# Sixteen tiles written out, and a mask added to x by four accumulating DMAs instead of sixteen GpSimd additions

## The edit

The loop is gone, and the 16 steps are written out. SBUF no longer holds the spread mask, and SyncE no longer loads it. Four DMAs that GpSimd issues, one for each batch, read the mask row from HBM for all 128 partitions and four tiles and add it to x in SBUF. They are issued ahead of the steps. VectorE waits for the first before the first product is added, and for the other three before the first step.

```diff
-    LOOPED = 2
...
-        mask_sb = sb("mask_sb", [P, B, D], F32)
...
-        mask_loaded = sem("mask_loaded")
...
-        xm_done = sem("xm_done")
+        masked = [sem(f"masked{b}") for b in range(B)]
...
-        def steps(eng, step):
-
-            with eng.Fori(0, LOOPED) as b:
-                for j in range(TB):
-                    step(b, j, None)
-            for b in range(LOOPED, B):
-                for j in range(TB):
-                    step(b, j, TB * b + j)
...
+        def steps(step):
+
+            for n in range(NT):
+                step(n, n // TB, n % TB)
...
-            sp.dma_start(mask_sb[:, :, :],
-                         mask.rearrange("b o s -> o b s").to_broadcast([P, B, D])).then_inc(mask_loaded, 16)
...
-            def add_mask(n, b):
-
-                pool.tensor_tensor(x_sb[:, n, :], x_sb[:, n, :], mask_sb[:, b, :], ALU.add).then_inc(xm_done, 1)
+            def add_mask(b):
+
+                if b == 0:
+                    pool.wait_ge(st_done, NT)
+                    pool.wait_ge(z_done, NT - len(POOL_Z))
+                    pool.wait_ge(z_pool_done, len(POOL_Z))
+                pool.dma_start(x_sb[:, b * TB:(b + 1) * TB, :],
+                               mask[b:b + 1, 0:1, :].to_broadcast([P, TB, D]), accum_op=ALU.add).then_inc(masked[b], 16)
...
             quantise_first(1)
-            pool.wait_ge(mask_loaded, 16)
-            add_mask(0, 0)
+            add_mask(0)
             gate_rest(0)
+            add_mask(1)
             quantise_first(3)
-            add_mask(1, 0)
             gate_rest(1)
-            for n in range(2, TB):
-                if n == TB - 1:
-                    pool.wait_ge(z_done, NT - len(POOL_Z))
-                add_mask(n, 0)
+            add_mask(2)
+            add_mask(3)
...
             quantise_first(LAST_FIRST)
-            add_mask(TB, 1)
...
                 def while_gathering():
-                    if ahead(known, TB + 1):
-                        add_mask(n + TB + 1, b + 1 + (j + 1) // TB)
                     pool.wait_ge(gathered[j], 16 * (b + 1))
...
-                if ahead(known, 2):
-
-                    if known is None:
-                        act.wait_ge(quant_done, tiles_through(n + NFIRST - 2) + 1)
-                    else:
+                if ahead(n, 2):
+
+                    if n >= 2:
                         act.wait_ge(sum_done, n - 1)
...
             def add_product(n):
 
-                dve.wait_ge(xm_done, n + 1)
                 dve.wait_ge(prod_done, n + 1)
...
             dve.wait_ge(deq_done, 1)
+            dve.wait_ge(masked[0], 16)
             add_product(0)
...
             dve.wait_ge(bias_set, 1)
-
-            def step(b, j, known):
-                n = TB * b + j
+            for b in range(1, B):
+                dve.wait_ge(masked[b], 16)
+
+            def step(n, b, j):
```

More of the change, by code:

```diff
@@ L225, in build, with unit_of @@
         LAST_STEP = NT - 7
-        def unit_of(n, known):
-            if known is not None and known > LAST_STEP:
+        def unit_of(n):
+            if n > LAST_STEP:
                 return ()
-            if known is not None and known == LAST_STEP:
+            if n == LAST_STEP:
                 return (("x", NT - 1),)
-            if known is not None and known == LAST_STEP - 1:
+            if n == LAST_STEP - 1:
                 return (("x", NT - 3), ("x", NT - 2))
@@ L245, in x_quantised @@
             return (5, 6, 7, 8, 10)[t] if t < 5 else min(2 * (t + 2), 2 * NT)
[L247 to L252, removed]
         def w_quantised(b):
@@ L258, in build, with last_tile, ahead @@
         block = es.enter_context(nc.Block())
-        def steps(eng, step):
-            with eng.Fori(0, LOOPED) as b:
-                for j in range(TB):
-                    step(b, j, None)
-            for b in range(LOOPED, B):
-                for j in range(TB):
-                    step(b, j, TB * b + j)
[L269 to L274, removed]
+        def steps(step):
+            for n in range(NT):
+                step(n, n // TB, n % TB)
+        def last_tile(n):
+            return n == NT - 1
+        def ahead(n, k):
+            return n + k < NT
         POOL_Z = (2, 3, 6, 7, 8, 9, 10, 11, 12, 13)
@@ L394, in _ @@
             quantise_first(LAST_FIRST)
-            add_mask(TB, 1)
-            def step(b, j, known):
-                n = TB * b + j
+            def step(n, b, j):
                 pool.wait_ge(row_done, n + 1)
-                unit = unit_of(n, known)
+                unit = unit_of(n)
                 if len(unit) == 2:
@@ L411, in while_gathering @@
                 def while_gathering():
-                    if ahead(known, TB + 1):
-                        add_mask(n + TB + 1, b + 1 + (j + 1) // TB)
                     pool.wait_ge(gathered[j], 16 * (b + 1))
                 if unit:
-                    pool.wait_ge(qx_T, n + 2 + (known is not None and known >= LAST_STEP - 1))
-                    quantise(unit, n + NFIRST, (j + NFIRST) % 2, (j + 5 + (known == LAST_STEP)) % 4, while_gathering,
+                    pool.wait_ge(qx_T, n + 2 + (n >= LAST_STEP - 1))
+                    quantise(unit, n + NFIRST, (j + NFIRST) % 2, (j + 5 + (n == LAST_STEP)) % 4, while_gathering,
                              n if len(unit) == 2 else None)
-                elif not last_tile(known):
+                elif not last_tile(n):
                     while_gathering()
-                if last_tile(known):
+                if last_tile(n):
                     return
                 pool.tensor_tensor(x_sb[:, n, :], x_sb[:, n, :], z2[:, j, :], ALU.add).then_inc(sum_done, 1)
-            steps(pool, step)
+            steps(step)
         @block.scalar
@@ L548, in step @@
                     values(unit, (j + NFIRST) % 2)
-                if ahead(known, 4):
+                if ahead(n, 4):
                     copy_qxT(n + 4, j % 2)
-                if ahead(known, 2):
-                    if known is None:
-                        act.wait_ge(quant_done, tiles_through(n + NFIRST - 2) + 1)
-                    else:
+                if ahead(n, 2):
+                    if n >= 2:
                         act.wait_ge(sum_done, n - 1)
                     layernorm2(n + 2, (j + 2) % 4, j % 2)
-                if ahead(known, 2):
+                if ahead(n, 2):
                     leading(n + 2, j % 2)
-                if ahead(known, 3):
+                if ahead(n, 3):
                     root2(n + 3, (j + 3) % 2)
-            steps(act, step)
+            steps(step)
         @block.vector
@@ L872, in _, with step @@
             dve.wait_ge(bias_set, 1)
-            def step(b, j, known):
-                n = TB * b + j
+            for b in range(1, B):
+                dve.wait_ge(masked[b], 16)
+            def step(n, b, j):
                 par, slot = j % 2, (j + NFIRST) % 2
-                unit = unit_of(n, known)
+                unit = unit_of(n)
                 wait_scores = lambda: dve.wait_ge(scores_done, n + 1)
-                head = COLS[-1][0] if last_tile(known) else 0
+                head = COLS[-1][0] if last_tile(n) else 0
                 wait_top = lambda: dve.wait_ge(top_done, n + 1)
@@ L917, in step @@
                     shifts(n + NFIRST, slot, 1, wait_stats)
-                elif ahead(known, 3):
+                elif ahead(n, 3):
                     wait_stats()
-                if ahead(known, 3):
+                if ahead(n, 3):
                     variance2(1 - par)
-                if ahead(known, 2):
+                if ahead(n, 2):
                     rest(n + 2, par)
-                if ahead(known, 3):
+                if ahead(n, 3):
                     epsilon2(n + 3, 1 - par)
-                if last_tile(known):
+                if last_tile(n):
                     dve.wait_ge(gathered[j], 16 * (b + 1))
@@ L930, in step @@
                                           ALU.add).then_inc(last_sum_done, 1)
-            steps(dve, step)
+            steps(step)
         @block.tensor
@@ L1001, in _, with step @@
             pe.wait_ge(wlo_pool_done, POOL_GATES)
-            def step(b, j, known):
-                n = TB * b + j
+            def step(n, b, j):
                 pe.wait_ge(lo_done, n + 1)
                 for c, (lo, hi) in enumerate(COLS):
[L1008 to L1011, removed]
+                    if c == 1 and ahead(n, 3):
+                        transpose_qx(n + 3, (j + 3) % 4, x_quantised(n + 3))
+                    if c == NC - 1 and ahead(n, 1):
+                        if ahead(n, 3):
                             pe.wait_ge(qxT_done, n + 4)
@@ L1014, in step @@
                     last = score(j % 2, j % 2, lo, hi)
-                    if last_tile(known) and c == NC - 2:
+                    if last_tile(n) and c == NC - 2:
                         last.then_inc(head_done, 1)
                 last.then_inc(scores_done, 1)
-                if ahead(known, 3):
```

(3 more changed lines are left out.)

## The computation

```python
x_dq = fp8_quant_dequant(layernorm(x))          # one scale for the whole tensor
w_dq = fp8_quant_dequant(ctx)
x = x + (x_dq @ w_dq + mask)                    # the mask has one row of 512 per batch
scores = layernorm(x) @ gate_w.T + gate_b
max_idx = argmax(scores, axis=-1)
replacement = vector_pool[min(max_idx, 1249), 16]
x = x + where(max_idx == 1250, layernorm(x), replacement)
```

## The kernel as it stood

| | |
|---|---|
| time, median of 3 runs | 210.96 us (210.78 to 211.09) |
| the profiled execution: its own time, its span | 210.31 us, 208.5 us |
| VectorE (DVE) busy | 176.3 us, 85% of the span |
| TensorE (PE) busy | 144.0 us, 69% |
| GpSimd (POOL) busy | 125.3 us, 60% |
| ScalarE (ACT) busy | 73.9 us, 35% |
| mask additions, L359 on POOL | 16, 20.9 us in all |
| gather issues, L406 on POOL | 16, mean 1178 ns, 3.6 us from issue to landing |
| VectorE in the chain that ended last | 56% of the span |

### Its profile

How to read it: one execution, slowest core, us unless ns; L and a number is a source line. 1 busy time by engine, 2 the same in 40 slices (tenths; PEclk the granted TensorE clock), 3 DMA queues, 4 the chain that set the end, 5 groups by cost and what they waited for, 6 DMA issues and landing times.

```text
span 208.5 us, 2687 instructions
## 1 busy us (share of the span) xinstructions
PE 144.0 (69%) x801; PEld 81.4 (39%) x811; DVE 176.3 (85%) x388; ACT 73.9 (35%) x115; POOL 125.3 (60%) x112
## 2 busy tenths in 40 slices
PE   0000004435569996789899898988989999999910
PEld 0000004334233643354564545635446466455500
DVE  2799998999978999999999899999999966964551
ACT  2300607575636632434434344343423223112000
POOL 1200215888495398978879788797887662241440
PEclk9999999957556999999999999999999999999995
DMA  6999998000000000111311113111122122113123
GB/s 228 356 386 394 387 367 304 5 0 0 0 0 3 0 0 2 53 53 50 101 50 50 50 50 101 50 50 50 53 101 66 70 70 83 68 50 104 58 93 101
DMA packets 9560, 21.15 MB, mean 101 GB/s; under 512 B 747, under 2 KB 1003, under 8 KB 9422
## 3 DMA queue, kind: packets, MB, share of 16 engines
q1 hardware_dynamic: 8270, 16.84, 22.2%
q0 software_dynamic: 1280, 4.19, 6.7%
HBM read 16.83 MB, written 4.19 MB: 101 GB/s over the span
## 4 chain that ended last, share of the span: by engine, by line
DVE 56%; PE 21%; issue 10%; DMA 5%; ACT 4%; DVEq 1%; POOL 1%; SPq 0%; POOLq 0%
DVE magic L572 8%; DVE val L587 8%; DVE idx L903 7%; PE scores L959 6%; PE scores L961 6%; PE scores L960 6%; DVE cmax L681 4%; DVE magic L580 4%; DMA ctx_sb<-in_ctx 4%; DVE x_sb L600 4%; DVE mv_stats L608 3%; DVE stats L758 3%; DVE cmax L769 3%; DVE z2lo L643 2%; PE prod L946 2%
## 5 line engine op out<-in xcount | busy, mean ns | idle before, releaser
L959 PE MATMUL scores<-whi,z2lo 128*128 128x512 f16 (+1 forms) x192 | 65.9, 343 | 6.3 <-DVE z2lo L643 6.3
L960 PE MATMUL scores<-wlo,z2hi 128*128 128x512 f16 (+1 forms) x192 | 65.8, 343 | 0.0
L961 PE MATMUL scores<-whi,z2hi 128*128 128x512 f16 (+1 forms) x192 | 65.6, 342 | 0.0
L959 PEld LDWEIGHTS scores<-whi,z2lo 128*128 128x128 f16 x192 | 18.8, 98 | 25.0 <-DVE z2lo L643 12.5
L406 POOL DMA_INDIRECT z<-in_L_ffn_vector_pool,pool_row x16 | 18.9, 1178 | 13.8 <-DVE pool_row L907 12.2
L424 POOL TENSOR_TENSOR x_sb<-x_sb,z 128x512 f32 (+1 forms) x15 | 19.0, 1266 | 11.8 <-DMA z<-in_L_ffn_vector_pool,pool_row 11.8
L974 PE MATMUL prod<-ident,spread 128*128 128x128 f32 x2 | 0.9, 460 | 34.7 <-DVE spread L693 34.7
L961 PEld LDWEIGHTS scores<-whi,z2hi 128*128 128x128 f16 x192 | 18.8, 98 | 15.6 <-issue 0.6
L960 PEld LDWEIGHTS scores<-wlo,z2hi 128*128 128x128 f16 x192 | 18.8, 98 | 12.6 <-issue 0.3
L367 POOL TENSOR_SCALAR z_sb<-x_sb,small 128x512 f32<-128x512 f32 x10 | 7.6, 767 | 26.3 <-DVE small L672 26.3
L903 DVE FIND_INDEX8 idx<-top,sums 128x8 uint32<-128x1251 f32 x16 | 23.3, 1455 | 0.0
(11 more groups left out here) (86 smaller groups left out, 227.6 us busy)
## 6 DMA issues: line engine op xcount, KB each, us to landing
ctx_sb<-in_ctx SPq DMA_DIRECT2D x4, 1024.0 KB, 13.4
out<-x_sb SPq DMA_DIRECT2D x15, 256.0 KB, 2.0
x_sb<-in_x SPq DMA_DIRECT2D x3, 1024.0 KB, 14.2
gate_sb<-in_L_ffn_gate_w SPq DMA_DIRECT2D x1, 1280.0 KB, 15.6
x_sb<-in_x SPq DMA_DIRECT2D x2, 512.0 KB, 3.7
gate_sb<-in_L_ffn_gate_w SPq DMA_DIRECT2D x1, 1024.0 KB, 14.4
mask_sb<-in_mask_Bx1xS_ff SPq DMA_DIRECT2D x1, 1024.0 KB, 13.2
gb<-in_L_ffn_gate_b SPq DMA_DIRECT2D x1, 625.5 KB, 14.1
```

The costliest lines, as they stand in the source:

```text
L959: pe.matmul(dst, z2lo[:, par, k, :], whi[:, k, lo:hi], start=k == 0, stop=False)
L960: pe.matmul(dst, z2hi[:, par, k, :], wlo[:, k, lo:hi], start=False, stop=False)
L961: last = pe.matmul(dst, z2hi[:, par, k, :], whi[:, k, lo:hi], start=False, stop=k == KT - 1)
```

## On the chip

Change in run time: +0.65%.

| | before | after |
|---|---|---|
| time, median of 8 runs | 210.62 us (209.82 to 211.09) | 211.80 us (211.08 to 213.25) |
| ratio, 95% interval | | 1.0065 (1.0037 to 1.0094) |
| the profiled execution: its own time, its span | 210.31 us, 208.5 us | 213.25 us, 211.5 us |
| POOL busy | 125.3 us | 111.2 us |
| DVE busy | 176.3 us | 176.5 us |

The change makes the kernel 0.65% slower, about 1.4 us; faster was forecast. The profiled execution after the change is the longest of its eight, so the two spans differ by more than the medians. About 1.3 us of that is in the loads: VectorE started on the first piece of ctx at 9.55 us before and at 10.83 us after, and from there to the scale of x both traces take the same 36.1 us.

A forecast was written before the change was run, and what follows sets the result against it. The prediction took GpSimd's chain, in a ring with VectorE, to set each step's pace. Gains of 0.5 + 0.9 + 1.3 = 2.7 us off 210.96 gave about 208.3 us, range 204.5 to 214.

The forecast's parts named there:

- In a steady step the addition lies in the shadow of the gather: Stage of tiles: GpSimd still waits 0.23 us for gathered rows after the addition; removal gains 0 to 0.1 us a step, 0.5 in all.
- The first step gains 0.9 us: First step: the addition holds GpSimd from 79.95 to 81.66 with VectorE's magics behind it; removing it gains 0.9 us.
- Ahead of the steps the addition holds a VectorE operation; 1.3 us gained there: Before the tiles: the addition at 47.45 holds a 1.27 us VectorE operation, and GpSimd's next work moves too; gain 1.3 us.
- The first DMA lands in 6 to 8 us, just in time: Ahead of the tiles: a 1 MB accumulating transfer takes 6 to 8 us; the first must land before about 56 us.
- Four transfers are issued where GpSimd waits anyway, at about 1.2 us each: On GpSimd: four transfer issues, about 1.2 us each by the gather's issue, fall where it waits anyway.
- Writing out gives nothing, as both kinds of step have the same period: Eight looped tiles: writing them out gives nothing, since looped and written-out steps have the same period.
- The strongest way to slower: transfers of 10 us or more, one behind the other: First tiles wait for all four serial accumulating transfers, 10 us or more each; time about 217 us; chance of slower overall 0.24.

## Looking back

### Why the prediction was wrong

The kernel became 0.65% slower because the first accumulating DMA costs about 2 us on the path ahead of the steps, more than the 1.8 us that all sixteen additions had cost, and because writing out the steps costs about 1 us more. The prediction's sum had gains alone, 2.7 us, and put both of these at nothing. With the first DMA alone left out, the changed kernel took 209.87 us instead of 211.80, a ratio of 0.9968 to the kernel before. With the loop put back and the four DMAs kept it took 210.75 us, a ratio of 1.0013. In the traces the account closes: the additions give back 1.8 us, the first DMA takes 2.4 us, the other three nothing, the written-out steps 1.1 us, together +1.7 us (the medians say +1.2 us, the ratio +1.4 us).

- *In a steady step the addition lies in the shadow of the gather.* Right, more so than forecast: 0.5 us in all was given to it, and with the four DMAs in place and the loop kept the fourteen steps behind the first took 112.29 us against 112.30 before the change. The addition's time became a longer wait for the gather.
- *The first step gains 0.9 us.* Right: from the first index search to the second it went from 9.48 to 8.57 us.
- *Ahead of the steps the addition holds a VectorE operation; 1.3 us gained there.* This step failed, with the sign: from the operation that makes the scale of x, ahead of the steps, to the first index search it grew by 1.5 us, from 32.12 to 33.63. The addition had held VectorE's magics (the operation that makes the rounding constants of the quantising), but it had also kept GpSimd's next work, a 2.6 us piece of the split gate, back until the magics were nearly through. The DMA's issue, which the sum took as free, takes GpSimd 1.5 us, as long as the addition (1.48 us), and the magics then wait for the issue and the gate piece: 4.07 us instead of 1.27. With the mask left out altogether the stretch is only 0.9 us shorter than with the additions, so not even that gives 1.3 us.
  The Trainium skill says it in "SBUF — State Buffer", "Who interferes with whom": GpSimd and some VectorE operations share a pair of ports, the one that issues first holds it for its whole instruction, and the other is blocked. The trace before agrees: the addition began ahead of the magics, and they ended 0.15 us behind it. The trace after agrees in part: the magics, begun during the DMA's issue, ended 0.29 us behind the gate piece, though the gate piece began 0.68 us after them.
- *The first DMA lands in 6 to 8 us, just in time.* This step failed too: it landed 10.9 us after its issue, the four in 10.3 to 14.6 us, and the addition of the first product waited 1.25 us. The estimate came from a plain load; the accumulating transfers moved 159 GB/s with the DMA engines full, the loads 350. With that wait alone taken away (the DMA sent to dead tiles) the kernel took 211.10 us, ratio 1.0023; so the issue and the landing share the price, in the traces 1.6 and 0.8 us of 2.4.
  The Trainium skill's "DMA: Bandwidth & Descriptors", "Anatomy of one DMA — SWDGE (gpsimd) path", gives 2.0 us plus bytes over 436 GB/s, an estimate of 4.4 us for 1 MB. The measured landings of the accumulating transfers after the change, 10.3 us and more, differ from it and decide.
- *Four transfers are issued where GpSimd waits anyway, at about 1.2 us each.* Only three cost nothing, and the issues took 1.3 to 1.9 us. With the first one issued 8 us earlier, its landing no longer mattered, but the 1.5 us of the issue pushed a GpSimd operation onto another VectorE operation (1.66 us instead of 0.68), and the kernel took 211.24 us.
- *Writing out gives nothing, as both kinds of step have the same period.* This step failed: it costs. Most steps keep their period, but in each of the six traces without the loop the fourteen steps behind the first took 0.75 to 1.5 us longer than before, and the longest gather took 4.4 to 5.7 us, against 3.9 and 4.1 us in the two kernels with the loop. It isn't that a written-out step is longer: after the change 0.91 of the extra 1.09 us lies behind the ninth index search, in steps that were written out before as well. Loads of instructions lie in the same stretches: of all gathers on record, 13 took more than 4.0 us, and each of them has a 16 KB load between issue and landing. After the change, for instance, in the tenth step (timeline, POOL; then the DMA view from 160 to 168 us):

```profile
161.35 1.04 POOL L390 DMA_INDIRECT z<-in_L_ffn_vector_pool,pool_row  x1
166.41 1.15 POOL L329 TENSOR_TENSOR qx<-val,magic 128x512 bf16<-128x512 f32 x1 [4.02 <-DMA z<-in_L_ffn_vector_pool,pool_row]
```

```profile
q8 instruction: 1, 0.02, 1.3%
...
z<-in_L_ffn_vector_pool,pool_row POOLq DMA_INDIRECT x1, 4.9
```

- *The strongest way to slower: transfers of 10 us or more, one behind the other.* The transfers were that slow, but only the first was waited for at length, so the price was about 2 us and not the 6 that the forecast of 217 us held. The direction came out as this rival had it, by another sum.

What stays open: that the instruction loads delay the gathers was seen side by side and not tried by itself; four gathers with such a load in them took 3.6 to 3.9 us. The size of that cost is loose too: written out alone the kernel took 210.96 us, ratio 1.0012 (0.9985 to 1.0039), which allows at most 0.8 us, while with the DMAs in place writing out made 1.05 us between the medians (210.75 and 211.80 us). Why the magics got through behind the addition and not behind the issue, and why an accumulating DMA is that slow, no run shows.

### What to carry to other kernels

Work moved off an engine that waits anyway buys nothing there; look in one step for what the engine does right after, and if it waits for a DMA the time only turns into a longer wait. A DMA issued by GpSimd still occupies GpSimd, here as long as one of the additions it replaced, so its place in GpSimd's order, and which VectorE operation runs beside what follows, has to be costed like that of any operation. Time an accumulating DMA on its own before placing a wait on it, and don't take a loop apart for its own sake: here that brought nothing and cost up to 1 us.

### What the runs showed of the hardware that was not expected

- An accumulating DMA of 1 MB from HBM into SBUF landed 9.5 to 15.5 us after its issue in all runs; alone in the queues it took 10.3 us. Four of them filled the DMA engines for 25 us at 159 GB/s, where plain loads went at 350 GB/s.
- GpSimd was held 1.3 to 1.9 us by one such issue, against a mean of 1.2 us for the issue of a gather of 128 rows.
- A gather landed in 3.3 to 4.1 us in the two kernels with the loop; each of the six written-out traces has one that took 4.4 to 5.7 us. All 13 gathers of over 4.0 us have a 16 KB load of instructions between issue and landing; of the 115 others, 4 have one.
